# Tokens in two sets of expert lists: the first set's expert steps inside the attention of a one-core transformer layer

## What was changed

The first 12 units are routed into one set of lists, the other 20 into a second. The first set's counts are read at pipeline step 16. Its 16 expert steps begin at pipeline step 18: in each pipeline step one expert step is turned, the one before it goes through its first layer, and the one before that through its second. They use the banks of the scores. The second set's 24 expert steps follow the attention, each with a shared unit beside it; 8 shared units stand ahead of them. The sums and stores of the first 24 tiles of tokens (6 chunks) run beside the second set's expert steps, the other 10 chunks after them. The three staging buffers become a ring of 12 units. Each set has 8 spare tiles, so there are 40 expert steps in all, for 36 before. Counts and tile lists of a set are made by the same operations as before.

```diff
-GROUP_UNITS = (4,) * 7 + (2, 1, 1)
+LIST_UNITS = (12, 20)
+GROUP_UNITS = (4, 4, 2, 1, 1) + (4, 4, 4, 2, 2, 1, 1, 1, 1)
 GT = UT * max(GROUP_UNITS)
-STAGES = 3
+RING = 12
 
 ROW = DIM + 2
...
+ETILES = tuple(TOPK * u * UTOK // ETILE + SPARES for u in LIST_UNITS)
+STEPS = tuple(t // 2 for t in ETILES)
...
-EARLY = 6
-SLOTS = 8
+EARLY = UNITS - STEPS[1]
+SLOTS = 6
+SLOTS0 = 3
+COUNTED0 = LIST_UNITS[0] + 4
+BEGIN0 = LIST_UNITS[0] + 6
 CG = 4
...
+            WB0 = sa("WB0", [128, SLOTS0 * 2 * WROW])
             WB = LATE[:, :].rearrange("p (s t c) -> p s t c", s=SLOTS, t=2)
+            WB_FIRST = WB0[:, :].rearrange("p (s t c) -> p s t c", s=SLOTS0, t=2)
+            YC0 = WB0[:, 0:SLOTS0 * TOPK * CG * DIM].rearrange("p (b s t d) -> p b s t d", b=SLOTS0, s=TOPK, t=CG)
...
-            IDX = sa("IDX", [128, STAGES, TOPK, GT], i32)
-            STAGE = sa("STAGE", [128, STAGES, TOPK, GT, ROW])
+            IDX = sa("IDX", [128, TOPK, RING * UT], i32)
+            STAGE = sa("STAGE", [128, TOPK, RING * UT, ROW])
...
-            TX, H, SH, ZP, YP = PS[0], PS[1:3], PS[3:5], PS[5], PS[6:8]
+            TX, H, SH, ZP = PS[0], PS[1:3], PS[3:5], PS[5]
+            YP = ((PS[3][:, 0:2 * DIM], PS[3][:, 2 * DIM:4 * DIM]), (PS[6][:, 0:2 * DIM], PS[7][:, 0:2 * DIM]))
...
+                    if n == COUNTED0:
+                        sp.wait_ge(counts_known, 1)
+                    if n in (COUNTED0, COUNTED0 + 1):
+                        for x in range(4):
+                            pad(0, 4 * (n - COUNTED0) + x)
+                    k = n - BEGIN0
+                    if is_first(k):
+                        if k >= SLOTS0:
+                            sp.wait_ge(yb_done, 2 * (k - SLOTS0) + 2)
+                        load_weights(k, w0_in[k % SLOTS0])
+                    k = n + 1 - BEGIN0
+                    if is_first(k):
+                        if k == 0:
+                            sp.wait_ge(meta_done, 1)
+                            sp.wait_ge(padded[0], 16 * (EXPERTS + 1))
+                            for o in range(LIST_UNITS[0]):
+                                sp.wait_ge(scattered[o % RING], rows_sent(o))
+                        if k >= SLOTS:
+                            sp.wait_ge(sent[k % SLOTS], results_sent(k - SLOTS))
+                        load_rows(k)
...
+                for j in range(STEPS[1]):
+                    k = STEPS[0] + j
+                    sp.wait_ge(sent[k % SLOTS], results_sent(k - SLOTS))
+                    load_weights(k, w1_in[j % SLOTS])
+                    if j == 0:
+                        sp.wait_ge(padded[1], 16 * (EXPERTS + 1))
+                        for o in range(UNITS - RING, UNITS):
+                            sp.wait_ge(scattered[o % RING], rows_sent(o))
+                    load_rows(k)
+                    c = chunk_at(j, 6)
+                    if c is not None:
+                        if c == 0:
+                            for b in range(SLOTS):
+                                sp.wait_ge(sent[b], 64 * ((STEPS[0] - b + SLOTS - 1) // SLOTS))
+                        if c >= SLOTS0:
+                            sp.wait_ge(y0_added, c - SLOTS0 + 1)
+                        for s in range(TOPK):
+                            sp.dma_start(YC0[:, c % SLOTS0, s, :, :], y_tiles[s, :, c * CG:(c + 1) * CG, :]).then_inc(y0_in[c % SLOTS0], 16)
...
+                def turn_rows(k):
+
+                    pe.wait_ge(rows_in[k % SLOTS], rows_landed(k))
+                    if k >= 1:
+                        pe.wait_ge(tx_out, k)
+                    for p in range(2):
+                        for a in range(2):
+                            last = nc.tensor.transpose(TX[:, p * ETILE + a * 128:p * ETILE + a * 128 + 128],
+                                                       XB[:, k % SLOTS, p, a, 0:DIM], ident)
+                    last.then_inc(tx_ready, 1)
+
+                def first_layer(k):
+
+                    pe.wait_ge(tx_out, k + 1)
+                    if k >= 1:
+                        pe.wait_ge(ht_done, 2 * k)
+                    if k < STEPS[0]:
+                        pe.wait_ge(w0_in[k % SLOTS0], 32 * (k // SLOTS0 + 1))
+                    else:
+                        j = k - STEPS[0]
+                        pe.wait_ge(w1_in[j % SLOTS], 32 * (j // SLOTS + 1))
+                    for p in range(2):
+                        cols = XTB[:, k % 2, p * ETILE:(p + 1) * ETILE]
+                        nc.tensor.matmul(H[p][:, 0:ETILE], weights_of(k)[:, p, 0:128], cols, start=True, stop=True)
+                        nc.tensor.matmul(H[p][:, ETILE:2 * ETILE], weights_of(k)[:, p, 128:256], cols, start=True,
+                                         stop=True).then_inc(h_ready, 1)
+
+                def second_layer(k):
+
+                    for p in range(2):
+                        pe.wait_ge(ht_done, 2 * k + 1 + p)
+                        if k >= 1:
+                            pe.wait_ge(yb_done, 2 * k if list_of(k) == 0 else 2 * k - 1 + p)
+                        for a in range(2):
+                            last = nc.tensor.matmul(YP[list_of(k)][p][:, a * DIM:(a + 1) * DIM], HT[:, k % 2, p, a * 128:a * 128 + 128],
+                                                    weights_of(k)[:, p, 256:384], start=True, stop=True)
+                        last.then_inc(y_ready, 1)
...
+                        if first_done(n - 1):
+                            pe.wait_ge(tx_out, first_done(n - 1))
+                            pe.wait_ge(ht_done, 2 * first_done(n - 2))
+                            pe.wait_ge(yb_done, 2 * first_done(n - 3))
                         scores(i)
...
-                    if w == UNITS - 1:
-                        inner_ahead(0)
-                    if v == UNITS - 1:
-                        inner_ahead(1)
+                    k = n - BEGIN0
+                    if is_first(k) or is_first(k - 2):
+                        pe.wait_ge(sub_done, 2 * min(n + 1, UNITS))
+                    if is_first(k - 2):
+                        second_layer(k - 2)
+                    if is_first(k - 1):
+                        first_layer(k - 1)
+                    if is_first(k):
+                        turn_rows(k)
...
+                def gate_tiles(k):
+                    for p in range(2):
+                        act.wait_ge(h_ready, 2 * k + p + 1)
+                        nc.scalar.activation(SG[:, p, :], H[p][:, 0:ETILE], ACT.Silu, bias=weights_of(k)[:, p, 384:385]).then_inc(sg_done, 1)
+
+                def weigh_results(k):
+                    if k >= 2:
+                        act.wait_ge(sent[(k - 2) % SLOTS], results_sent(k - 2))
+                    for p in range(2):
+                        act.wait_ge(yb_done, 2 * k + 1 + p)
+                        for a in range(2):
+                            nc.scalar.activation(YW[:, k % 2, p, a, :], YB[:, p, a, :], ACT.Copy,
+                                                 scale=XB[:, k % SLOTS, p, a, DIM:DIM + 1]).then_inc(yw_done, 1)
...
+                    k = n - BEGIN0
+                    if is_first(k - 1):
+                        gate_tiles(k - 1)
...
+                    if is_first(k - 2):
+                        weigh_results(k - 2)
...
+                def copy_turned(k):
+                    dve.wait_ge(tx_ready, k + 1)
+                    nc.vector.tensor_copy(XTB[:, k % 2, :], TX[:, :]).then_inc(tx_out, 1)
+
+                def inner_tiles(k):
+                    for p in range(2):
+                        dve.wait_ge(sg_done, 2 * k + p + 1)
+                        nc.vector.scalar_tensor_tensor(out=HT[:, k % 2, p, :], in0=H[p][:, ETILE:2 * ETILE], scalar=weights_of(k)[:, p, 385:386],
+                                                       in1=SG[:, p, :], op0=ALU.add, op1=ALU.mult).then_inc(ht_done, 1)
+
+                def results_of(k):
+                    for p in range(2):
+                        dve.wait_ge(y_ready, 2 * k + (2 if list_of(k) == 0 else 1 + p))
+                        if k >= 1:
+                            dve.wait_ge(yw_done, 4 * k - 2 + 2 * p)
+                        nc.vector.tensor_tensor(YB[:, p, :, :], YP[list_of(k)][p].rearrange("p (a d) -> p a d", a=2),
+                                                spread(weights_of(k)[:, p, 386:386 + DIM], 1, 2), ALU.add).then_inc(yb_done, 1)
...
+                    k = n - BEGIN0
+                    if is_first(k - 2):
+                        results_of(k - 2)
+                    if is_first(k - 1):
+                        inner_tiles(k - 1)
+                    if is_first(k):
+                        copy_turned(k)
...
+                def add_results(c):
+                    dve.wait_ge(y0_in[c % SLOTS0], 32 * (c // SLOTS0 + 1))
+                    own_v.done(nc.vector.tensor_tensor(YC0[:, c % SLOTS0, 0], YC0[:, c % SLOTS0, 0], YC0[:, c % SLOTS0, 1], ALU.add))
+                    dve.wait_ge(x_done, EARLY + 1 + c * CG // UT)
+                    own_v.wait()
```

(153 more changed lines are left out.)

264 lines of the change are left out of this document (93 added, 171 removed).

## The computation

```python
# D = 128, H = 16
scores = einsum(q, k) / SQRT_DK; scores = where(mask | future, NEG, scores)
x = x + tanh(g_xattn) * (softmax(scores) @ v) @ WO      # q from layernorm(x)
xt = layernorm(x)
top_w, top_i = top_k(softmax(xt @ gate_w.T + gate_b), 2)
expert_e(xt) = (silu(xt @ w1e.T + b1e) * (xt @ w3e.T + b3e)) @ w2e.T + b2e
z = (silu(xt @ ws1.T + bs1) * (xt @ ws3.T + bs3)) @ ws2.T + bs2
x = x + tanh(g_ffn) * (sum over the two experts of top_w * expert(xt) + z)
```

## Baseline

| what | value |
|---|---|
| time, median of 3 runs | 630.01 us (629.86 to 631.49) |
| profiled execution, its own time | 628.15 us |
| span of the profiled execution | 626.3 us |
| busy: PE, VectorE (DVE), ScalarE (ACT), GpSimd (POOL) | 487.4, 414.9, 322.9, 324.8 us |
| GpSimd, scatters of list rows (L944) | 128, mean 986 ns |
| GpSimd, scatters of results (L996) | 144, mean 959 ns |
| window 440 to 560 us: PE groups of the shared units (L451, L453, L550) | 16.4, 16.4, 16.9 us; 64, 64 and 128 instructions, 4, 4 and 8 for each unit |
| loads of results to the chunks (L1026), stores (L1049) | 32 of 256 KB, 16 of 256 KB |

### Profiler output for the unedited kernel

One profiled execution on the slowest core, in us unless ns is written; L12 is line 12 of the kernel. 1 busy time (PEld: TensorE's weight loads), 2 busy tenths in 40 slices (PEclk: granted clock), 3 DMA queues, 4 the chain that ended last, 5 costly groups with the idle time before them and its releaser, 6 DMA issues. The chain is left out here.

```text
span 626.3 us, 21772 instructions
## 1 busy us (share of the span) xinstructions
PE 487.4 (78%) x8743; PEld 409.6 (65%) x8743; DVE 414.9 (66%) x1224; ACT 322.9 (52%) x773; POOL 324.8 (52%) x452
## 2 busy tenths in 40 slices
PE   3788999889888889899754578999999999993000
PEld 2566777767667667767653467898888889883000
DVE  4667788778868778787752464665676666653076
ACT  2557767767767667677550222554555555552000
POOL 0012136665665756656667540777767776677100
PEclk9999999999999999999995698999999999997555
DMA  4221322423223332331211469456666666611398
GB/s 159 79 69 45 95 72 80 130 92 111 84 89 115 98 116 78 105 104 52 71 49 52 132 168 291 154 180 204 203 201 202 203 204 199 199 56 50 97 384 340
DMA packets 61188, 84.79 MB, mean 135 GB/s; under 512 B 11008, under 2 KB 36736, under 8 KB 60928
## 3 DMA queue, kind: packets, MB, share of 16 engines
q1 hardware_dynamic: 49648, 60.47, 31.3%
q0 software_dynamic: 8704, 17.97, 8.6%
q10 hardware_dynamic: 2736, 4.96, 2.1%
HBM read 52.82 MB, written 24.28 MB: 123 GB/s over the span
## 5 line engine op out<-in xcount | busy, mean ns | idle before, releaser
L996 POOL DMA_INDIRECT expert_results<-YW,XB x144 | 138.1, 959 | 75.2 <-ACT YW L703 40.6
L944 POOL DMA_INDIRECT routed_rows<-STAGE,IDX x128 | 126.2, 986 | 41.8 <-issue 35.2
L618 ACT ACTIVATE PT<-BANKS 128x512 f32<-128x512 f32 x128 | 69.6, 594 | 32.2 <-PE BANKS L421 31.8
L703 ACT ACTIVATE YW<-YB,XB 128x128 f32<-128x128 f32 x144 | 46.0, 390 | 58.8 <-DVE YB L929 51.4
L957 POOL TENSOR_TENSOR VE<-MV,EPSV 128x4 f32<-128x4 f32 (+1 forms) x35 | 6.8, 194 | 132.0 <-DVE MV L739 124.5
L421 PE MATMUL BANKS<-CST,LATE 128*128 128x128 f32 x512 | 69.3, 278 | 2.9 <-issue 1.4
L744 DVE TENSOR_REDUCE MX<-BANKS 128x16 f32<-128x1024 f32 x32 | 39.2, 1224 | 46.5 <-PE BANKS L406 46.5
L668 ACT ACTIVATE STAGE<-X,NB,RS 128x128 f32<-128x128 f32 x64 | 28.1, 486 | 76.9 <-POOL RQ L972 53.3
L421 PEld LDWEIGHTS BANKS<-CST,LATE 128*128 128x128 f32 x512 | 54.7, 140 | 13.7 <-issue 10.5
L432 PE MATMUL BANKS<-VX,PT 128*32 128x18 f32 x4096 | 50.3, 188 | 15.9 <-issue 15.7
L917 DVE SCALAR_TENSOR_TENSOR HT<-BANKS,LATE,SG 128x256 f32<-128x256 f32 x72 | 34.8, 484 | 35.8 <-ACT SG L693 35.4
(11 more groups left out here) (113 smaller groups left out, 1035.5 us busy)
## 6 DMA issues: line engine op xcount, KB each, us to landing
LATE<-in_experts SPq DMA_DIRECT2D x72, 257.0 KB, 2.9
XB<-routed_rows SPq DMA_DIRECT2D x72, 130.0 KB, 3.0
XCT<-in_inputs_t SPq DMA_DIRECT2D x32, 256.0 KB
YC<-expert_results SPq DMA_DIRECT2D x32, 256.0 KB, 6.2
X<-in_x SPq DMA_DIRECT2D x32, 128.0 KB, 3.4
LATE<-QK SPq DMA_DIRECT2D x128, 32.0 KB
out<-X ACTq DMA_DIRECT2D x16, 256.0 KB, 5.5
STAGE<-STAGE SPq DMA_DIRECT2D x7, 512.0 KB, 3.8
```

The costliest lines, as they stand in the source:

```text
L618: return nc.scalar.activation(dst, src, ACT.Copy)
L703: nc.scalar.activation(YW[:, (j - 1) % 2, p, a, :], YB[:, p, a, :], ACT.Copy, scale=XB[:, (j - 1) % SLOTS, p, a, DIM:DIM + 1]).then_inc(yw ...
L944: nc.gpsimd.indirect_dma_start(routed[:, :], bass.IndirectOffsetOnAxis(ap=IDX[:, g.buf, s, t:t + 1], axis=0), STAGE[:, g.buf, s, t, :], No ...
L996: nc.gpsimd.indirect_dma_start(results[:, :], bass.IndirectOffsetOnAxis(ap=XB[:, b, p, a, DIM + 1:DIM + 2].bitcast(i32), axis=0), YW[:, b ...
```

## Expected

The prediction took TensorE (PE) to bound both the attention and the late stage; attention +50, late stage -43, its start +3 and the end -16 us netted -6 us: 624 us, range 608 to 642.

## Timing with the edit

Run time went up by 2.2%.

The changed kernel takes 643.2 us (median; 641.82 to 644.16), the kernel before 629.6 us beside it: ratio 1.0219, 95% interval 1.0187 to 1.0252. It is slower by about 14 us. The profiled execution took 642.8 us, with a span of 641.0 us.

What follows compares the result with a forecast made beforehand.

Steps and rivals of the forecast that it cites:

- PE bounds both stages, so moving work between them gains little by itself: Attention and late stage: PE busy 202.9 of 240 us and 115.2 of 120 us, so moving PE work alone gains little.
- Attention +50 us: Attention: 16 expert steps add 53 us of PE, little idle filled; steps grow from 9.2 to about 12.5 us: +50 us.
- Start of the late stage +3 us: Before the late expert steps: two more shared units ahead and the tile list made first, +3 us.
- a little in the drain: After the last unit's scores: a small unsized addition, counted within the attention's +50 us.
- The strongest way to a slower kernel: Attention: GpSimd's 4 routing plus 4 result scatters might set a 13.5 us step; attention +64 us, 638 us in all.
- Late stage -43 us: Late expert steps: 24 of 3.3 + 2.5 us at 96% busy, 145 us, against 36 at 5.2 us, 188 us.
- End -16 us: Kernel's end: 10 chunks instead of 16 in the 46 us without PE, forecast to save 16 us.

## Review

### Why the prediction was wrong

The forecast was 624 us, 6 us faster than before; the kernel measured 643.2 us, 14 us slower.

**Main cause.** GpSimd, an engine that was busy for only 52% of the span before, sets the last mixed steps (attention steps that carry expert work too), and the loss falls in the drain, the steps after the last unit's scores. The change puts 4 scatters of results into every attention step from which an expert step comes out, beside 4 scatters of routed rows, and from pipeline step 27 on it raises these to 6. Ten issues at 1.26 us and 2 us of small operations are a step of 14.7 us with no wait of 1 us or more between, while PE needs about 11.3 us (113.07 us in 10 steps). With at most 4 scatters of rows a step, and nothing else changed, the kernel measured 635.0 us and ratio 1.0055, for 1.0219: 10 of the 14 us. The drain fell from 60.5 to 47.4 us, and in it ScalarE's waits for GpSimd's scale and offset from 10.1 to 2.4 us. With the first set's pads (filler rows behind its lists) also stored earlier, so that SyncE can load the first rows sooner, it measured 630.4 us and ratio 1.0002 (0.9972 to 1.0033). These two together are the whole loss against the kernel before. The pads' share, 0.5%, is the weaker part: it came out alike with 6 scatters (640.5 us for 643.2) and with 4, each time with intervals that overlap. The 6 us that were forecast as a gain are not found with the two edits either.

**Step by step.**

- "PE bounds both stages, so moving work between them gains little by itself": right for the late stage (98% busy), half right for the attention. A mixed step took 12.76 us, for 9.58 us of a step before, at about the same busy share of PE (89% and 87%). The forecast was 12.5 us, from 9.2. But PE did not set the mixed step: with ScalarE's table loads gone and 4 scatters of rows, 12 steps of the same PE work took 146.95 us for 154.17, PE 91% busy.
- "Attention +50 us": +53.0, close in part by luck. Of it 12 steps at 3.3 us are 40 us (114.75 us to 154.88 us for the steps from unit 19 to 31). Some 8 us are a wait that the forecast did not have: PE stood still for the first rows. I had checked when the lists were full, and not where the load stands in SyncE's order. This wait stands in for work that the 50 us held and that came later: the last three of the 16 expert steps are turned only in the drain.
- "Start of the late stage +3 us": this is the term that failed; it measured +25.2 us (from the last unit's scores to the first rows of the late expert steps, 65.1 us before and 90.3 after). Two more shared units were in it. It left out that the drain, whose steps had been short, now carries expert work, and that GpSimd issues 10 DMAs in each of its steps. I had treated "a little in the drain" as a remainder. Of the 22 us too many, GpSimd's extra scatters are about 10; with 4 scatters of rows this stretch was still 80.2 us, 15 more than before, and how this divides among the expert work in the drain, the table loads and GpSimd's steps of 12.2 us without a wait, no run shows. The kernel before had a stall of its own there (ScalarE waited 16.95 us for a scatter before it could reuse a staging buffer), which the trace of the changed kernel, with its ring of 12 units, does not have; the freed time was used up as well. In the kernel before:

```profile
347.50 0.88 ACT L668 ACTIVATE STAGE<-X,NB,RS 128x128 f32<-128x128 f32 x2 [16.95 <-DMA routed_rows<-STAGE,IDX]
...
348.52 0.66 PE L491 MATMUL BANKS<-CST,STAGE 128*128 128x128 f32 x2 [12.71 <-ACT STAGE L668]
```

- The strongest way to a slower kernel was named: "GpSimd, 4 scatters of rows beside 4 of results, 638 us". The engine and the price of an issue were right, the count was not. The diff says 6 for the last steps. The terms given sum to 12.1 us (8 issues at 1.26 us and 2 us), not to the 13.5 us that the 638 us were worked out from. With 4 and 4, GpSimd's steps measured 12.2 us, just below the 12.8 us of a mixed step, and do not set it while units still enter; with 6 and 4 they are 14.7 us and do.
- "Late stage -43 us": it gave -55.2. I took 96% busy and 6.05 us a step, and it was 98% and 5.78 us, 6 us for 23 steps; another 6 us are that I counted 24 steps where the window holds 23 intervals. Before, 35 intervals of 5.37 us came to the same 188 us as my 36 steps of 5.2, so that error did not show.
- "End -16 us": -8.3. From the first load of results to the end it is 36.6 us before (from 589.67 us) and 25.2 us after (from 615.76 us), 11.4 us less. But after the last scatter (ended 604.9 us, before 583.1) the first load comes 10.8 us later, for 6.6 before. The gap is 10.8 to 11.2 us in all six traces with the first set's expert steps inside the attention, and 7.3 us with it behind the attention. Why, no run shows.
- Not in the forecast at all: ScalarE changes its table twice a step, 32 loads of 1.28 us. They stand in the chain of a mixed step (timeline of the changed kernel, loads at 251.22 and 254.29 us):

```profile
251.22 1.28 ACT L734 ACT_TABLE_LOAD   x1
...
252.51 1.76 ACT L734 ACTIVATE LATE<-LATE,RQ 128x1024 f32<-128x1024 f32 x2
...
254.29 1.28 ACT L719 ACT_TABLE_LOAD   x1
...
255.59 0.84 ACT L719 ACTIVATE SG<-BANKS,WB 128x256 f32<-128x256 f32 x2
...
256.09 0.88 DVE L944 SCALAR_TENSOR_TENSOR HT<-BANKS,WB,SG 128x256 f32<-128x256 f32 x2
256.89 0.68 DVE L939 COPY XTB<-BANKS 128x512 f32<-128x512 f32 x1
...
257.93 0.60 PE L466 MATMUL BANKS<-TRI,IB 128*128 128x256 bf16 x4 [0.81 <-DVE XTB L939]
```

  Load, exp, load, gate, then VectorE empties the banks, then PE may write the next unit's scores into them. With Identity in place of Silu for these gates, which removes the loads, the kernel still measured 643.3 us; GpSimd was the next limit at 12.1 us a step, and its last steps stayed at 14.4 to 15.1 us. With GpSimd at 4 scatters of rows as well, 12 steps took 146.95 us for 154.17, and the kernel 628.5 us (ratio 1.0002, for 1.0055 with the 4 scatters alone). The Trainium skill, "ScalarE: Activation LUTs", section "What ACT_TABLE_LOAD costs", gives about 1283 ns for the load and about 1380 ns more for an engine drain at every change of table. The trace agrees with the first (1283 ns) and shows no second: the exp begins at 252.51 us, 0.01 us after the load ends, and so it is for 28 of the 32 loads; behind the other four ScalarE waits 2.4 to 4.0 us for TensorE.

**What it was worth to have the steps inside.** With the same two sets of lists, but the first set's expert steps run one after another behind the attention, the kernel measured 650.9 us, ratio 1.0338, for 643.2 us and 1.0219 inside. So the overlap as first written gives 1.2%. Two sets of lists cost 4 more expert steps, and a step is 3.3 us in the attention by these traces: about 13 us, an estimate and not run, which is more than these 8 us. With 4 scatters of rows and the earlier pads the kernel with the steps inside stands at 630.4 us and 1.0002, some 20 us below the one with the steps behind (which had neither edit): more than the estimate for the extra steps, and still only level with the kernel before.

### What to carry to other kernels

When work is moved beside a stage that one engine bounds, add up every engine's instructions for one step there, the issuing of DMAs included, and do it for the fullest step, not the mean one: in the changed kernel GpSimd, busy for 54% of the span, went without a wait of a microsecond for 100 us. Read each queue in its own order around the first moved step, since a load can be late only because other issues stand ahead of it. And ask which function tables the two kinds of work need before they share ScalarE.

### What the runs showed of the hardware

- An indirect scatter of 128 rows holds GpSimd for 0.96 us (median; the means are 0.98 and 0.99 us) and the next follows 0.30 us later, whether its rows are 520 or 512 bytes (L1075 and L1083); ten of them are 12.6 us in order.
- Where PE waited, the granted clock was lower, and the same matmuls took longer. In the step with the 8.01 us wait it was 0.73 of full speed, and 1.00 in the ten steps that follow. From the scores of unit 29 to the first shared unit it was 0.82 with 6 scatters of rows (PE busy for 72% of the time) and 0.91 with 4 (78%), and the same 1007 or 1008 matmul instructions were 63.3 and 57.1 us of PE time.
- A change of ScalarE's table took 1.28 us in each of the 32 loads, with 0.02 us before it, and where ScalarE did not wait for TensorE, 0.01 us behind it.
